# Moving half of the last layers' products to GpSimd in the tail of a DLRM tower kernel, and reordering the tail

## The edit

In the tail, for layer 2 of tile 6 and both layers of tile 7, GpSimd multiplies the whole second half of the outputs in two pieces of four, and VectorE adds up all eight outputs of that half. VectorE's multiplies and ScalarE's sums of that half are gone. VectorE adds up the last four outputs of tile 6 after the first multiplies of tile 7. TensorE sums z0 of the last tile before it transposes p, and folds z0 right after. The last tile's y and p lie in slots of the ring `prod` that are no longer in use, so that they wait for no buffer of tile 6. Some ScalarE and TensorE work of the towers changes its place in the order.

```diff
-POOL_O = 5
+POOL_PIECE = F // 4
@@ y and p of the last tile
+        def y_of(t, layer):
+            if is_last(t):
+                flat = prod[:, 16 * (layer - 1):16 * layer, :].rearrange("p s e -> p (s e)")
+                return flat.rearrange("p (h c o e) -> p h c o e", h=2, c=F // 4, o=F // 2)
+            return y[:, :, :, :, :]
+        def p_of(t):
+            if is_last(t):
+                flat = prod[:, SLOT[5]:SLOT[5] + 2, :].rearrange("p s e -> p (s e)")
+                return flat.rearrange("p (c l o i) -> p c l o i", c=F // 4, l=2, o=F)
+            return p_sb[:, :, :, :, :]
@@ GpSimd, scale_outputs
-                    pool.wait_ge(y_summed, 4 * t + 2)
-                pool.wait_ge(y_shared, 2 * late_count(t) + layer - 1)
-                a = p_sb[:, :, layer - 1, F - POOL_O:F, :].rearrange("p c o i -> p c (o i)")
...
+                    pool.wait_ge(y_summed, sums_done(t, 1))
+                    pool.wait_ge(y_shared, 2 * late_count(t) + 1)
+                for i in range(0, F // 2, POOL_PIECE):
+                    o = F // 2 + i
+                    a = p_of(t)[:, :, layer - 1, o:o + POOL_PIECE, :].rearrange("p c o i -> p c (o i)")
+                    b = h[:, parity, (layer - 1) * F:layer * F]
+                    out_ = y_of(t, layer)[:, 1, :, i:i + POOL_PIECE, :].rearrange("p c o (i g) -> p c (o i) g", g=F)
+                    pool.tensor_tensor(out_, a.unsqueeze(3).to_broadcast([P, F // 4, POOL_PIECE * 4, F]),
+                                       b.unsqueeze(1).unsqueeze(1).to_broadcast([P, F // 4, POOL_PIECE * 4, F]),
+                                       ALU.mult).then_inc(y_pooled, 1)
@@ ScalarE, copy_p
-                if is_last(t):
-                    act.wait_ge(y_pooled, 1)
-                act.copy(p_sb[:, :, :, :, :], p_ps[:, :, :, :, :]).then_inc(p_copied, 1)
+                act.copy(p_of(t), p_ps[:, :, :, :, :]).then_inc(p_copied, 1)
@@ ScalarE, finish
-                sum_layer(t - 1, other, 2, 0)
+                sum_layer(t - 1, other, 2, 0, end=F // 4, whole=False)
                 copy_p(t)
-                sum_layer(t - 1, other, 2, 1, end=F // 2 - SHARED)
+                sum_layer(t - 1, other, 2, 0, first=F // 4)
+                sum_layer(t, parity, 1, 0, end=F // 4, whole=False)
                 relu_hid2(t - 2)
                 copy_h(t - 1)
-                sum_layer(t, parity, 1, 0)
-                sum_layer(t, parity, 1, 1, end=F // 2 - SHARED)
-                copy_score(t - 2)
+                sum_layer(t, parity, 1, 0, first=F // 4)
                 relu_hid1(t - 1)
                 sum_layer(t, parity, 2, 0)
+                copy_score(t - 2)
                 relu_hid2(t - 1)
-                sum_layer(t, parity, 2, 1, end=F // 2 - SHARED)
                 copy_score(t - 1)
@@ VectorE, share_layer
-            def share_layer(t, parity, layer):
+            def share_layer(t, parity, layer, first=None, end=F // 2):
...
-                for i in range(F // 2 - SHARED, F // 2):
+                if first is None:
+                    first = 0 if pooled(t, layer) else F // 2 - SHARED
+                for i in range(first, end):
+                    if pooled(t, layer) and i % POOL_PIECE == 0:
+                        dve.wait_ge(y_pooled, F // 2 // POOL_PIECE * (2 * late_count(t) + layer - 2)
+                                    + i // POOL_PIECE + 1)
@@ VectorE, finish
                 scale_layer(t - 1, other, 2, 0)
-                scale_layer(t - 1, other, 2, 1)
-                share_layer(t - 1, other, 2)
+                share_layer(t - 1, other, 2, 0, POOL_PIECE)
                 copy_z0_part(t)
                 copy_z0(t, parity)
                 scale_layer(t, parity, 1, 0)
-                scale_layer(t, parity, 1, 1)
+                share_layer(t - 1, other, 2, POOL_PIECE)
                 share_layer(t, parity, 1)
                 scale_layer(t, parity, 2, 0)
-                scale_layer(t, parity, 2, 1)
                 share_layer(t, parity, 2)
@@ TensorE, turn_pt and finish
-                need(pe, y_ready, 4 * t)
+                need(pe, y_ready, 4 * t - 1 if is_last(t) else 4 * t)
...
                 odd_round(t)
+                sum_z0(t)
                 turn_pt(t)
-                sum_z0(t)
+                fold_z0(t)
                 top2(t - 2)
-                fold_z0(t)
                 turn_h(t - 1, 1 - parity, t)
+                top1(t - 1)
                 top3(t - 2)
-                top1(t - 1)
                 top2(t - 1)
```

More of the change, by code:

```diff
@@ L226, in scaled, with sums_done @@
             if is_last(t):
-                return 4 * t + 3 * (layer - 1) + (3 if half else 2 if i >= F // 4 else 1)
+                return 4 * t - 1 + 2 * (layer - 1) + (2 if i >= F // 4 else 1)
             return 4 * t + 2 * (layer - 1) + half + 1
+        def sums_done(t, layer):
+            if is_last(t):
+                return 4 * t + layer - 1
+            return 4 * t + 2 * layer - (1 if pooled(t, layer) else 0)
         def pooled(t, layer):
@@ L507, in sum_layer @@
                     o = layer * F + half * (F // 2) + i
-                    last = act.activation(y[:, half, :, i, :], y[:, half, :, i, :], ACT.Relu,
+                    y_t = y_of(t, layer)
+                    last = act.activation(y_t[:, half, :, i, :], y_t[:, half, :, i, :], ACT.Relu,
                                           bias=bias_all[:, o:o + 1], accum_out=h[:, parity, o:o + 1])
@@ L701, in scale_layer @@
                     dve.wait_ge(p_copied, t + 1)
-                if layer == 1:
+                if layer == 1 and not is_last(t):
                     need(dve, y_summed, 4 * t - 1 + half if exists(t - 1) else 0)
-                    if half == 1 and is_last(t):
-                        dve.wait_ge(y_shared, 2)
                 if layer == 2 and half == 0:
-                    dve.wait_ge(y_summed, 4 * t + 2)
+                    dve.wait_ge(y_summed, sums_done(t, 1))
                     if is_late(t):
@@ L715, in scale_layer @@
                     pieces = [(0, F // 4), (F // 4, F // 4)]
-                elif half == 1 and pooled(t, layer):
-                    pieces = [(0, F // 2 - POOL_O)]
                 else:
@@ L724, in scale_layer @@
                     b = h[:, parity, (layer - 1) * F:(layer - 1) * F + z]
-                    out_ = y[:, half, :, i:i + n, :].rearrange("p c o (i g) -> p c (o i) g", g=F)
+                    out_ = y_of(t, layer)[:, half, :, i:i + n, :].rearrange("p c o (i g) -> p c (o i) g", g=F)
                     dve.tensor_tensor(out_[:, :, :, 0:z],
@@ L729, in scale_layer @@
                                       ALU.mult).then_inc(y_ready, 1)
-            def share_layer(t, parity, layer):
+            def share_layer(t, parity, layer, first=None, end=F // 2):
                 dve.wait_ge(zero_ready, 1)
-                dve.wait_ge(y_ready, scaled(t, layer, 1, F // 2))
-                if pooled(t, layer):
-                    dve.wait_ge(y_pooled, 2 * late_count(t) + layer - 1)
-                for i in range(F // 2 - SHARED, F // 2):
+                if not pooled(t, layer):
+                    dve.wait_ge(y_ready, scaled(t, layer, 1, F // 2))
+                if first is None:
[4 more added lines that the diff above has]
+                                    + i // POOL_PIECE + 1)
                     o = layer * F + F // 2 + i
-                    last = dve.scalar_tensor_tensor(out=y[:, 1, :, i, :], in0=y[:, 1, :, i, :],
+                    y_t = y_of(t, layer)
+                    last = dve.scalar_tensor_tensor(out=y_t[:, 1, :, i, :], in0=y_t[:, 1, :, i, :],
                                                     scalar=bias_all[:, o:o + 1],
@@ L744, in share_layer @@
                                                     op0=ALU.add, op1=ALU.max, accum_out=h[:, parity, o:o + 1])
-                last.then_inc(y_shared, 1)
+                if end == F // 2:
+                    last.then_inc(y_shared, 1)
             def tile(t, parity):
@@ L923, in turn_h @@
                 pe.wait_ge(ctx_loaded[parity], loads(t, parity))
-                pe.wait_ge(y_summed, 4 * t + 4)
+                pe.wait_ge(y_summed, sums_done(t, 2))
                 if is_late(t):
```

## The program it belongs to

```python
e = stack([tbl_f[ids[:, f]] for f in range(16)], axis=1)      # 1024 x 16 x 256
xk, outs = e, []
for i in range(3):
    z = einsum('bfe,bge->bfge', e, xk).reshape(B, 256, 256)   # all products of two features
    z = relu(einsum('bce,oc->boe', z, Ws[i]) + bs[i][None, :, None])
    z = sum(z, axis=-1)                                       # B x 16
    outs.append(z)
    xk = broadcast_to(z[:, :, None], (B, 16, 256))
h = concatenate(outs + [dense_ctx], axis=1)                   # B x 64
h = relu(h @ W_top1 + b_top1)                                 # 512
h = relu(h @ W_top2 + b_top2)                                 # 256
y = h @ W_top3
```

## Baseline

| what | value |
|---|---|
| median of 3 runs | 309.8 us (309.74 to 310.93) |
| profiled execution | 312.47 us, its span 310.6 us |
| VectorE busy | 281.1 us, 91% of the span |
| GpSimd busy | 246.7 us, 79% |
| ScalarE busy | 242.6 us, 78% |
| TensorE matmuls busy | 239.4 us, 77% |

### Its profile

One profiled execution on the slowest core, in us unless ns is written; L12 is line 12 of the kernel. 1 busy time (PEld: TensorE's weight loads), 2 busy tenths in 40 slices (PEclk: granted clock), 3 DMA queues, 4 the chain that ended last, 5 costly groups with the idle time before them and its releaser, 6 DMA issues.

```text
span 310.6 us, 5690 instructions
## 1 busy us (share of the span) xinstructions
PE 239.4 (77%) x2107; PEld 111.5 (36%) x2107; DVE 281.1 (91%) x161; ACT 242.6 (78%) x728; POOL 246.7 (79%) x188
## 2 busy tenths in 40 slices
PE   0548896699488698788896898679868888896456
PEld 0423233233242135323542245223532254234345
DVE  0599999979999977999999999999999999998770
ACT  1324434269976969998998989998998898998893
POOL 5777788898888978898889988897889899963330
PEclk9957999799959899999999999999999999997867
DMA  3533321311332032212221033203221110000000
GB/s 87 163 101 109 111 70 44 94 37 35 85 87 69 3 102 71 71 32 58 80 87 51 20 91 93 77 0 88 68 84 37 49 56 0 2 4 1 2 0 1
DMA packets 9309, 18.02 MB, mean 58 GB/s; under 512 B 4553, under 2 KB 5121, under 8 KB 9282
## 3 DMA queue, kind: packets, MB, share of 16 engines
q0 software_dynamic: 6144, 16.79, 18.9%
q1 hardware_dynamic: 3138, 0.87, 1.4%
HBM read 17.64 MB, written 0.00 MB: 57 GB/s over the span
## 4 chain that ended last, share of the span: by engine, by line
PE 24%; ACT 23%; DVE 22%; issue 14%; POOL 14%; DMA 2%; DVEq 0%; ACTq 0%; POOLq 0%
ACT y L508 14%; PE acc L844 14%; POOL rows L328 11%; DVE prod L678 9%; DVE y L726 6%; DVE prod L681 5%; ACT xt L430 2%; POOL odd L355 2%; PE mlp L947 2%; ACT relu L449 2%; DMA rows<-in_tbl,idx 2%; PE x_ps L818 2%; PE x_ps L947 2%; ACT diag L439 2%; PE mlp L911 1%
## 5 line engine op out<-in xcount | busy, mean ns | idle before, releaser
L678 DVE TENSOR_TENSOR prod<-xt,x_ps 128x1024 f32<-128x1024 f32 (+10 forms) x48 | 156.7, 3310 | 3.0 <-ACT xt L430 3.0
L328 POOL DMA_INDIRECT rows<-in_tbl,idx x128 | 122.4, 956 | 35.6 <-issue 34.3
L844 PE MATMUL acc<-prod,w 128*32 128x512 f32 x896 | 112.9, 623 | 29.3 <-ACT relu L449 10.1
L508 ACT ACTIVATE y<-y,bias_all 128x256 f32<-128x256 f32 x232 | 114.6, 500 | 2.0 <-DVE y L726 1.8
L726 DVE TENSOR_TENSOR y<-p_ps,h 128x1792 f32<-128x1792 f32 (+3 forms) x34 | 62.5, 1853 | 4.8 <-ACT y L508 2.6
L818 PE MATMUL x_ps<-ident,rows 128*128 128x128 f32 x256 | 43.0, 300 | 23.7 <-DMA rows<-in_tbl,idx 19.0
L430 ACT COPY xt<-x_ps 128x512 f32<-128x512 f32 x64 | 36.9, 589 | 28.6 <-PE x_ps L818 28.5
L844 PEld LDWEIGHTS acc<-prod,w 128*32 128x32 f32 x896 | 27.3, 112 | 83.8 <-issue 72.2
L681 DVE TENSOR_TENSOR prod<-xt,x_ps 128x3072 f32<-128x3072 f32 (+2 forms) x16 | 53.5, 3376 | 0.0
L818 PEld LDWEIGHTS x_ps<-ident,rows 128*128 128x128 f32 x256 | 30.2, 152 | 50.3 <-issue 37.2
L346 POOL TENSOR_TENSOR prod<-xt 128x1024 f32<-128x1024 f32 (+1 forms) x18 | 48.0, 2690 | 0.1
(11 more groups left out here) (75 smaller groups left out, 152.0 us busy)
## 6 DMA issues: line engine op xcount, KB each, us to landing
rows<-in_tbl,idx POOLq DMA_INDIRECT x128, 2.7
w<-in_W_top SPq DMA_DIRECT2D x1, 512.0 KB
idx<-in_ids SPq DMA_DIRECT2D x8, 8.0 KB, 1.9
w<-in_W_top SPq DMA_DIRECT2D x1, 128.0 KB
h<-in_dense_ctx SPq DMA_DIRECT2D x8, 8.0 KB, 2.1
w_rows<-in_L_rec_Ws SPq DMA_DIRECT2D x1, 48.0 KB
bias_all<-in_L_rec_bs SPq DMA_DIRECT2D x1, 24.0 KB
vec_rows<-in_b_top SPq DMA_DIRECT2D x1, 2.0 KB
```

What stands on the lines that cost most here:

```text
L328: pool.indirect_dma_start(out=rows[:, f, :], out_offset=None, in_=tables[f], in_offset=bass.IndirectOffsetOnAxis(ap=idx[:, parity, f:f + 1 ...
L508: last = act.activation(y[:, half, :, i, :], y[:, half, :, i, :], ACT.Relu, bias=bias_all[:, o:o + 1], accum_out=h[:, parity, o:o + 1])
L678: dve.tensor_tensor(out_, a, b, ALU.mult).then_inc(dve_mult, 1)
L844: last = pe.matmul(acc[ACC_OF_BANK[k]][32 * c:32 * c + 32, 0:cols], weights[:, half, :], groups[c][:, :, half * P:(half + 1) * P], start=( ...
```

## Timing with the edit

New time over old: 0.9951, so close to no change.

In 22 runs each, the kernel after the change takes 309.69 us (308.00 to 311.40), the kernel before 310.71 us (309.57 to 313.36). The ratio is 0.9951, 95% interval 0.9934 to 0.9969: about half a per cent faster, or 1.5 us. The ratio isn't that of the two medians, which would be 0.9967; the medians differ by 1.02 us. Runs more than 1.5% above the fastest of their kernel are left out of the ratios. The three runs shown of before had a median of 309.8, which lies in the lower part of the 22.

The account below looks back on a forecast made before the run. The tail was taken as one chain between VectorE, TensorE and ScalarE, with GpSimd nearly idle. The gain was 3.6 less 1.2 less 0.2, 2.2 us, giving 307.6 us, range 306.6 to 308.6.

Parts of the forecast that it names:

- the first term: Start of the last tile's first scaling, at 289.29 before: about 3.6 us earlier, with z0 summed first and GpSimd multiplying.
- The path of that link: Before tile 7's first scaling: z0 sums end near 284.0, transposes near 285.1, then ScalarE's copy of p near 285.7.
- The second and third steps: Tile 7's first to second scaling, 7.5 us, costing 1.2; then on to the last copy of h, costing 0.2.
- The third link: From tile 7's second scaling to the last copy of h, near 300.6 instead of 302.83; costs 0.2 us.
- GpSimd's piece of 1024 elements: GpSimd's multiply in the tail: 1.9 us, ready before VectorE wants it, since 1280 elements took 2.37.
- "What follows is unchanged": After the last copy of h, the last tower to the end: no difference in time from before.
- The rival: GpSimd and VectorE slow each other on y, stretching VectorE's 13 us of chain by 3.3 us to 310.9; slower had 0.04.

## Afterwards

### Why the prediction was right in direction and too high in size

**The outcome and its main cause.** The kernel became 0.5% faster (ratio 0.9951, 0.9934 to 0.9969; in a second comparison 0.9928, 0.9900 to 0.9955), because the first scaling of the last tile no longer stands behind VectorE's second half of tile 6 and behind z0, TensorE's sums of the first layer. From VectorE's multiply of tile 6 to that scaling it takes 5.0 and 5.1 us in two executions of the change, against 8.9 and 7.5 in two of the kernel before. About 1.0 us is given back where VectorE adds up eight outputs of a layer, 7.3 us to the second scaling instead of 6.3.

In that link the order of z0 counts for more than the rest of the change. With z0's old order put back into the changed kernel that first link took 6.64 us. All of these executions but the first of the old kernel had TensorE at a granted clock of 1.00 there, so 7.50 is the one to compare with. The change without the order, GpSimd's part above all, takes the link from 7.50 to 6.64, and that gain of 0.9 us is about what VectorE's eight sums then cost; the order takes it on to 5.0 or 5.1. In the timed runs neither part alone is clear of noise: z0's order alone in the old kernel gave a ratio of 1.0007 (0.9965 to 1.0049), the new kernel with the old order 0.9969 (0.9936 to 1.0003).

**The direction** was forecast as faster, and was. The forecast gave 0.78 to a gain of over 0.5%; the ratio lies at 0.49%, on the edge.

**The step that failed** is the size of the first term: that the first scaling would start 3.6 us earlier. In the execution that it was read from, one of 312.47 us where the median was 309.8, it gained 8.89 - 4.97 = 3.92 us. But there the transposes of p and the z0 sums took 1.09 + 2.13 = 3.22 us at a granted clock of 0.54, most of it at the lower of TensorE's two levels (1.2 and 2.4 GHz), after TensorE had stood idle for 2.65 us. In a second execution of the same kernel, of 310.81 us and so close to the median of the runs beside it (310.96), the idle stretch was 1.48 us, the granted clock stayed at 1.00, and the same work took 0.63 + 1.22 = 1.85 us. With that pair of executions the step is worth 7.50 - 5.14 = 2.36 us. About 1.4 us of the measured step was TensorE's clock in one execution. With 2.4 in place of 3.6 the forecast's own sum gives 1.0 us instead of 2.2, as the medians do; that it fits so well is partly luck, because later terms were off too.

**A saving was carried from one execution to the median of others.** A warning was visible beforehand, in the 312.47 us against the 309.8. Subtracted from the 312.47 us, the forecast gain of 2.2 gives 310.3, and the profiled execution of the change took 310.08; of its 22 timed runs none reached 307.6. From VectorE's multiply of tile 6 to the end the change is 2.10 and 2.71 us shorter in two pairs of executions, and 1.70 and 3.11 when they are paired crosswise, so no single pair could give the gain to a microsecond.

The Trainium skill, page "TensorE: Matmul & The Clock Gate", Part 1, says that an idle TensorE is throttled to half its clock, that activity releases it, and that the moment differs from run to run of one kernel. The traces agree: granted clocks of 0.50 and 1.00 during the same z0 sums in two executions of one kernel.

**The path of that link** was another than forecast, and its end near the forecast 285.7 us was luck. The copy of p was to follow TensorE's transposes, which were put at 285.1. The transposes ended at 283.46; the copy waited for ScalarE, which had four sums of tile 6 to do first, and the scaling started at 285.08. The second execution of the change shows the same wait.

**The second and third steps.** The second scaling was forecast 7.5 us after the first, and it took 7.28 and 7.27. The third link, forecast 0.2 us longer than before, came out shorter, 6.91 us against 7.23 and 7.36. GpSimd's piece of 1024 elements was put at 1.9 us, and two took 3.83.

**"What follows is unchanged"**, which put the last tower at no difference, is true of the code and not of the time. The last tower took 5.91 and 6.76 us in two executions of the old kernel, 7.08 and 5.91 in two of the new one. When TensorE was given useless products in its gaps, the new kernel's tower took 4.32 us at a granted clock of 1.00. So 7.08 us is no fixed price of the change; it is what the clock did in that execution. That the first pair's four links add up to 2.10 us, close to the forecast 2.2, is partly luck: the first three links gained 1.1 us more than forecast, and the tower gave back 1.17.

**The time itself** missed its range of 306.6 to 308.6 by 1.1 us. Of the distance from 307.6 to 309.69, 0.9 us is the starting point, which was 309.8 in three runs and 310.71 in 22; the remaining 1.2 us is the gain, 1.0 us by these medians (1.5 by the ratio) instead of 2.2.

**The rival** in the prediction, that GpSimd and VectorE slow each other, didn't come about. VectorE's sums start 0.39 to 0.40 us apart from 287.36 to 288.95, while GpSimd works until 288.88, and 0.40 us apart after that without it. The Trainium skill, page "SBUF — State Buffer", section "Who interferes with whom", says that a VectorE instruction with at most one input in SBUF, outside its modes with two ports, does not contend with GpSimd. The trace agrees: each of these VectorE instructions has p or the zero in PSUM as its other input, and no stretch shows.

**What stays open.** The two pairs of traces give 2.39 us and 2.65 us between the profiled executions, the medians 1.0 and 1.7. Two executions of each kernel are too few to say how often each pattern of the clock falls, so how the timed gain divides between the shorter chain and the clock is shown for single executions, not for the average. The new place of y and p and the reordered work of ScalarE and the towers were not run alone.

### What to carry to other kernels

Before a saving is read from one trace, look at how that execution's own time stands to the median, and at the granted clock in each link of the chain: a matmul stage at 1.2 GHz may be at 2.4 in the next execution, and removing it then saves little more than half, here 1.85 us instead of 3.22. Freeing a busy engine pays as far as the next engine that binds: here VectorE lost its multiplies and took over sums, and 1.0 us of the gain went there. What then decides may be an order: z0's order alone brought nothing that could be measured, and with VectorE freed it brought the first scaling forward by 1.67 us. In a tail of short matmuls with waits between them, TensorE's clock can be worth as much as a rearrangement: products that nobody reads, put into its gaps, alone gave the old kernel a ratio of 0.9953, the whole change 0.9951.

### What the runs showed of the hardware

One kernel's timed runs spread by 3.8 us (309.57 to 313.36 in 22 runs) on one core. The same sixteen matmul instructions of 128 columns took 2.00 us at a granted clock of 1.00 and 3.71 us at 0.50. Products that nobody reads, put into TensorE's gaps, made the old kernel faster: 310.36 us on a chip where it took 312.30 without them (ratio 0.9953, 0.9923 to 0.9982). With such products in the changed kernel it took 307.40 us there.
